# A fused GroupNorm, quantization and 1x1 convolution: five units kept on chip, a ring of five, twelve halved units

### What is the reference?

```python
# x: (16, 64, 256, 256) f32, weight: (64, 64, 1, 1)
def _gn(v, G=32, eps=1e-5):          # mean and variance over 2 channels x 256 x 256
    ...
    return ((g - m) / jnp.sqrt(s + eps)).reshape(v.shape)

def _act_quant(x):                   # one scale for the whole normalized tensor
    xc = jnp.clip(x, -8.0, 8.0)
    s = jnp.maximum(jnp.max(jnp.abs(xc)), 1e-8) / 127.0
    x_int = jnp.clip(jnp.round(xc / s), -127.0, 127.0)
    return x_int * s

def _weight_quant(w):                # ternary, one scale for each output channel
    s = jnp.maximum(jnp.mean(jnp.abs(w), axis=(1, 2, 3), keepdims=True), 1e-8)
    return jnp.clip(jnp.round(w / s), -1.0, 1.0) * s

out = x + conv1x1(_act_quant(_gn(x)), _weight_quant(weight))
```

### Which lines change?

KEPT goes from 4 to 5, so the ring has 5 slots; 11 units of SPLIT are read again, 6 of them ahead of the turn, and the fold slot is the fifth of these. HALVED_UNITS goes from 8 to 12, so there are 212 whole units of other batches and 24 half units. The sums of WHOLE are closed three columns before the last, its peaks, and the variances of both own batches, behind the last column; the square root of the own variances is taken there for both at once.

```diff
--- before.py
+++ after.py
@@ -34,8 +34,8 @@
 HALVED = 4
 BEHIND = 2
 PRODUCT_BUFS = 4
-KEPT = 4
-FOLD_SLOT_TURN = 5
+KEPT = 5
+FOLD_SLOT_TURN = 4
 SPLIT_EVERY = 8
 SPLIT_FROM = 16
 WHOLE_EVERY = 4
@@ -43,7 +43,7 @@
 CLOSED = (140, 180)
 HALF = UNIT // 2
 HALF_FOLD = FOLD // 2
-HALVED_UNITS = 8
+HALVED_UNITS = 12
 STATS = 135
 PITCH = UNIT + 256
 GROUPS_NORM = 32
@@ -91,13 +91,9 @@
 
 
     ended = [own_after["own", t, UNITS_OF - 1] + 1 for t in (SPLIT, WHOLE)]
-    closings = [(slice(0, CLOSED[0]), None), (slice(CLOSED[0], CLOSED[1]), None), (slice(CLOSED[1], N), None)]
-    closings = [(None, SPLIT), closings[0], closings[1], (None, WHOLE), closings[2]]
-    sums_after = {ended[t] + 1: t for t in (SPLIT, WHOLE)}
-    peaks_after = {ended[t] + 2: t for t in (SPLIT, WHOLE)}
-    std_after = {ended[t] + 6: t for t in (SPLIT, WHOLE)}
-    product_after = {(ended[t] + 3 if cols is None else cols.stop + 1): k for k, (cols, t) in enumerate(closings[:-1])}
-    assert list(product_after) == sorted(product_after) and ended[WHOLE] + 6 < N and ended[WHOLE] < UNITS
+    closings = [slice(0, CLOSED[0]), slice(CLOSED[0], CLOSED[1]), slice(CLOSED[1], N + OWN_BATCHES)]
+    product_after = {cols.stop + 1: k for k, cols in enumerate(closings[:-1])}
+    assert ended[SPLIT] + 2 < CLOSED[0] < WHOLE_FROM - 8 and ended[WHOLE] < UNITS
 
 
     squares = []
@@ -213,7 +209,7 @@
 
         OWN = slice(N, N + OWN_BATCHES)
         COLS = N + OWN_BATCHES
-        LATE_COLS = closings[-1][0]
+        LATE_COLS = closings[-1]
         neg_means = stage1(COLS)
         square_sums = stage1(COLS)
         peaks = stage1(COLS + 2)
@@ -290,10 +286,6 @@
         multiplied = sem("multiplied")
         combined = sem("combined")
 
-        def columns_of(k):
-            cols, t = closings[k]
-            return slice(N + t, N + t + 1) if cols is None else cols
-
         def width(u):
             return pieces[u][2].stop - pieces[u][2].start
 
@@ -406,7 +398,7 @@
             nc.scalar.activation(amax[:, 5:6], eps[:, :], ACT.Sqrt)
 
             def close_variances(k):
-                at = columns_of(k)
+                at = closings[k]
                 act.wait_ge(var_made, k + 1)
                 nc.scalar.activation(var_eps[:, at], var_ps[:, at], ACT.Identity,
                                      scale=-1.0, bias=eps[:, :]).then_inc(var_ready, 1)
@@ -460,11 +452,9 @@
                                          accum_out=square_sums[:, col]).then_inc(squared, 1)
                 if n - 1 in product_after:
                     close_variances(product_after[n - 1])
-                if n in std_after:
-                    t = std_after[n]
-                    act.wait_ge(own_var_ready, t + 1)
-                    nc.scalar.activation(std[:, t:t + 1], var_eps[:, N + t:N + t + 1], ACT.Sqrt).then_inc(std_guessed, 1)
             close_variances(len(closings) - 1)
+            act.wait_ge(own_var_ready, OWN_BATCHES)
+            nc.scalar.activation(std[:, :], var_eps[:, OWN], ACT.Sqrt).then_inc(std_guessed, 1)
             act.wait_ge(peak_ready, 1)
             nc.scalar.activation(amax[:, 1:2], amax[:, 0:1], ACT.Sqrt).then_inc(amax_guessed, 1)
 
@@ -536,24 +526,23 @@
                 one(own_max[:, at], own_max[:, at], own_min[:, at], None, ALU.max)
                 one(peaks[:, own_col], own_max[:, at], own_max[:, at], None, ALU.mult)
 
-            def over_variances(k):
-                at = columns_of(k)
-                dve.wait_ge(var_ready, k + 1)
-                if closings[k][0] is None:
-                    t = closings[k][1]
-                    nc.vector.tensor_scalar(var_eps[:, at], var_eps[:, at], shift_sq[:, t:t + 1], None,
+            def over_variances(at):
+                then(nc.vector.reciprocal(var_eps[:, at], var_eps[:, at]))
+                then(nc.vector.tensor_tensor(peaks[:, at], peaks[:, at], var_eps[:, at], ALU.mult))
+
+            def over_own_variances():
+
+                for t in range(OWN_BATCHES):
+                    own_col = slice(N + t, N + t + 1)
+                    nc.vector.tensor_scalar(var_eps[:, own_col], var_eps[:, own_col], shift_sq[:, t:t + 1], None,
                                             ALU.subtract).then_inc(own_var_ready, 1)
-                    dve.wait_ge(own_var_ready, t + 1)
-                    own_at = slice(t, t + 1)
-                    then(nc.vector.reciprocal(recip_own[:, own_at], var_eps[:, at]))
-                    one(peaks[:, at], peaks[:, at], recip_own[:, own_at], None, ALU.mult)
-                else:
-                    then(nc.vector.reciprocal(var_eps[:, at], var_eps[:, at]))
-                    then(nc.vector.tensor_tensor(peaks[:, at], peaks[:, at], var_eps[:, at], ALU.mult))
+                dve.wait_ge(own_var_ready, OWN_BATCHES)
+                then(nc.vector.reciprocal(recip_own[:, :], var_eps[:, OWN]))
+                then(nc.vector.tensor_tensor(peaks[:, OWN], peaks[:, OWN], recip_own[:, :], ALU.mult))
 
             def own_affine():
 
-                dve.wait_ge(std_guessed, OWN_BATCHES)
+                dve.wait_ge(std_guessed, 1)
                 then(nc.vector.reciprocal(recip_std[:, :], std[:, :]))
                 then(nc.vector.tensor_tensor(std[:, :], std[:, :], recip_own[:, :], ALU.mult))
                 then(nc.vector.tensor_tensor(std[:, :], std[:, :], recip_std[:, :], ALU.add))
@@ -566,16 +555,15 @@
                     dve.wait_ge(squared, squared_at[item])
                     nc.vector.tensor_reduce(peaks[:, n:n + 1], held(item) if n < UNITS else half_squares[n % 2], AX_X,
                                             ALU.max).then_inc(reduced, 1)
-                    if n in sums_after:
-                        own_sums(sums_after[n])
-                    if n in peaks_after:
-                        own_peaks(peaks_after[n])
+                    if n in (ended[SPLIT] + 1, N - 3):
+                        own_sums(WHOLE if n == N - 3 else SPLIT)
+                    if n == ended[SPLIT] + 2:
+                        own_peaks(SPLIT)
                     if n - 2 in product_after:
                         k = product_after[n - 2]
-                        over_variances(k)
-                        if closings[k][0] is not None:
-                            to = COLS + (k > 1)
-                            then(nc.vector.tensor_reduce(peaks[:, to:to + 1], peaks[:, columns_of(k)], AX_X, ALU.max))
+                        dve.wait_ge(var_ready, k + 1)
+                        over_variances(closings[k])
+                        then(nc.vector.tensor_reduce(peaks[:, COLS + k:COLS + k + 1], peaks[:, closings[k]], AX_X, ALU.max))
                 elif what == "mean":
                     n = item
                     dve.wait_ge(item_summed, at_item["half", n] + 1)
@@ -589,7 +577,11 @@
 
 
             dve.wait_ge(reduced, len(reduced_at))
-            over_variances(len(closings) - 1)
+
+            own_peaks(WHOLE)
+            dve.wait_ge(var_ready, len(closings))
+            over_own_variances()
+            over_variances(slice(LATE_COLS.start, N))
             nc.vector.tensor_reduce(largest[:, :], peaks[:, LATE_COLS.start:COLS + 2], AX_X, ALU.max).then_inc(rows_maxed, 1)
 
 
@@ -672,21 +664,18 @@
                 mm.then_inc(item_summed, 1)
                 if item[0] != "own" and item[1] in product_after:
                     k = product_after[item[1]]
-                    at, t = columns_of(k), closings[k][1]
-                    if t is None:
-
-                        pe.wait_ge(squared, squared_at["stream", at.stop - 1])
-                    else:
-
-                        pe.wait_ge(own_sq_summed, t + 1)
+                    at = closings[k]
+                    pe.wait_ge(squared, squared_at["stream", at.stop - 1])
                     if k > 0:
 
                         pe.wait_ge(var_ready, k)
-                    pe.matmul(var_ps[:, at], neg_mean if t is None else neg_mean_own, square_sums[:, at],
+                    pe.matmul(var_ps[:, at], neg_mean, square_sums[:, at],
                               start=True, stop=True).then_inc(var_made, 1)
 
             pe.wait_ge(squared, len(squares))
             pe.wait_ge(var_ready, len(closings) - 1)
+            pe.wait_ge(own_sq_summed, OWN_BATCHES)
+            pe.matmul(var_ps[:, OWN], neg_mean_own, square_sums[:, OWN], start=True, stop=True)
             unit_cols, half_cols = slice(LATE_COLS.start, UNITS), slice(UNITS, N)
             pe.matmul(var_ps[:, unit_cols], neg_mean, square_sums[:, unit_cols], start=True, stop=True)
             pe.matmul(var_ps[:, half_cols], neg_mean_half.broadcast_to([P, P]), square_sums[:, half_cols],
```

### What does the profiler show before the change?

One profiled execution on the slowest core, in us unless ns is written; L12 is line 12 of the kernel. 1 busy time (PEld: TensorE's weight loads), 2 busy tenths in 40 slices (PEclk: granted clock), 3 DMA queues, 4 the chain that ended last, 5 costly groups with the idle time before them and its releaser, 6 DMA issues.

```text
span 949.6 us, 9883 instructions; the slowest of 8 cores (941.9 to 949.6 us)
## 1 busy us (share of the span) xinstructions
PE 640.8 (67%) x2252; PEld 378.4 (40%) x2255; DVE 762.8 (80%) x503; ACT 719.3 (76%) x1044; POOL 642.1 (68%) x528
## 2 busy tenths in 40 slices
PE   3766767766777676777677776776777777566650
PEld 2444444444444454444444444444444446300000
DVE  2878877787787788787787798988988899799990
ACT  2969777887788788787788787877787788678860
POOL 4877878787787778888777888877788887200000
PEclk9999999999999999999999999999999998655555
DMA  9999999999999999999999999999999999999998
GB/s 276 331 332 335 338 333 337 337 337 336 336 336 338 338 335 333 340 339 339 338 337 339 340 334 340 338 340 335 335 342 338 322 273 318 333 332 333 348 353 285
DMA packets 45144, 315.26 MB, mean 332 GB/s; under 512 B 5152, under 2 KB 5152, under 8 KB 8224
## 3 DMA queue, kind: packets, MB, share of 16 engines
q1 hardware_dynamic: 44928, 314.59, 98.2%
q10 hardware_dynamic: 160, 0.03, 0.0%
HBM read 281.05 MB, written 33.55 MB: 331 GB/s over the span
## 4 chain that ended last, share of the span: by engine, by line
SPq 39%; DMA 32%; DVE 11%; issue 4%; PE 4%; ACT 4%; POOL 2%; DVEq 0%; ACTq 0%; POOLq 0%
SPq L340 39%; DMA slots<-others 31%; DVE slots L624 7%; PE product L670 3%; DVE levels L567 2%; ACT slots L459 2%; POOL slots L396 2%; DMA slots<-halves 1%; DVE levels L615 1%; PE product L706 1%; PE product L662 1%; ACT product L456 1%; ACT product L451 0%; ACT levels L478 0%; DVE stats L588 0%
## 5 line engine op out<-in xcount | busy, mean ns | idle before, releaser
L396 POOL TENSOR_TENSOR slots<-slots 128x512 f32<-128x512 f32 x512 | 640.2, 1273 | 170.6 <-DMA slots<-others 124.2
L670 PE MATMUL product<-slots,levels 128*128 128x256 f32 x1984 | 553.2, 405 | 217.5 <-POOL slots L396 185.2
L567 DVE TENSOR_REDUCE levels<-slots 128x1 f32<-128x2048 f32 x216 | 490.2, 2283 | 140.3 <-ACT slots L459 138.8
L670 PEld LDWEIGHTS product<-slots,levels 128*128 128x128 f32 x1984 | 347.6, 194 | 421.3 <-issue 390.5
L459 ACT ACTIVATE slots<-slots,levels 128x2048 f32<-128x2048 f32 x216 | 432.6, 2003 | 20.5 <-ACT product L456 0.7
L456 ACT ACTIVATE product<-product 128x256 f32<-128x256 f32 x216 | 79.3, 367 | 140.1 <-PE product L670 138.6
L588 DVE TENSOR_REDUCE stats<-slots 128x1 f32<-128x2048 f32 x64 | 145.5, 2276 | 0.0
L478 ACT ACTIVATE levels<-slots,stats 128x1024 int16<-128x1024 f32 (+1 forms) x66 | 79.4, 1213 | 18.5 <-PE product L706 17.2
L706 PE MATMUL product<-levels,w_lhsT 128*128 128x512 bf16 x125 | 63.7, 609 | 38.6 <-DVE levels L615 38.6
L624 DVE SCALAR_TENSOR_TENSOR slots<-product,stats,slots 128x1024 f32<-128x1024 f32 (+1 forms) x66 | 82.3, 1246 | 1.1 <-PE product L706 0.6
L419 ACT ACTIVATE product<-slots,stats 128x2048 f32<-128x2048 f32 x32 | 62.5, 1954 | 0.5 <-ACT product L428 0.2
(11 more groups left out here) (70 smaller groups left out, 37.6 us busy)
## 6 DMA issues: line engine op xcount, KB each, us to landing
slots<-others SPq DMA_DIRECT2D x216, 1024.0 KB, 33.7
slots<-own SPq DMA_DIRECT2D x44, 1024.0 KB, 33.0
out<-slots SPq DMA_DIRECT2D x28, 1024.0 KB, 25.0
slots<-halves SPq DMA_DIRECT2D x16, 512.0 KB, 9.6
out<-slots SPq DMA_DIRECT2D x8, 512.0 KB, 7.4
slots<-weight ACTq DMA_DIRECT2D x2, 16.0 KB, 7.7
```

The source lines that it names most:

```text
L396: pool.tensor_tensor(folded[i % 2][:, to:to + ADDED], held(item)[:, a:a + ADDED], held(item)[:, b:b + ADDED], ALU.add).then_inc(pair_folde ...
L567: nc.vector.tensor_reduce(peaks[:, n:n + 1], held(item) if n < UNITS else half_squares[n % 2], AX_X, ALU.max).then_inc(reduced, 1)
L670: mm = pe.matmul(to, sums, folded[i % 2][:, at:at + FOLD], start=opens and at == 0, stop=closes and at + FOLD == PAIRS * ADDED)
```

### What were the times without the change?

| | before |
|---|---|
| time, median of 3 | 949.62 us |
| the profiled execution's own time | 951.12 us |
| its span, slowest core | 949.6 us (cores: 941.9 to 949.6) |
| bytes moved by DMA on that core, mean rate | 315.26 MB, 332 GB/s |
| HBM read, written | 281.05 MB, 33.55 MB |
| busy: PE, DVE, ACT, POOL | 67%, 80%, 76%, 68% |
| reads of other units (1 MB), issue to landing | 216, median 33.7 us |
| reads of half units (0.5 MB) | 16, median 9.6 us |
| reads of own units (1 MB) | 44, median 33.0 us |
| stores of 1 MB | 28, median 25.0 us |

### Did it help?

The edit hardly moved the run time (+0.36%).

The changed kernel took 953.82 us (median of 10 runs, 951.65 to 956.10), beside 950.31 us for the kernel before on the same chip (10 runs, of which the 949.62 above is the median of three). The ratio is 1.0036, with a 95% interval of 1.0027 to 1.0045: about 3.4 us slower.

A forecast was written before the change was run, and what follows sets the result against it. The prediction took the kernel to be bound by its transfers, 315.26 MB in 949.6 us. Its terms, -3.1 + 2 + 1.5 = +0.4 us, were read as no change: 950.0 us, range 947.0 to 953.5.

The forecast's parts named there:

- one reload less: One 1 MB reload of the second batch removed, eleven in place of twelve: 3.1 us saved at about 335 GB/s.
- the shorter ring: While the last columns stream, five slots make the low-rate stretch start earlier and go deeper: a loss of 2 us.
- a thin queue at the turn: From statistics to output, 3.1 us less cover and 2.5 us more steps use up the spare: about 1.5 us lost.
- the halved units give part back: In the last columns' stream, half units from 212 on free their slots after the square, recovering part of the loss.
- The turn 2.5 us longer: Between last reduction and first store, own peaks (1.5 us) and four further small steps of some 0.25 us add 2.5 us.
- The cover of queued reloads exceeded the need by about 4 us: At the turn before the change, seven queued reloads (21.9 us) were estimated to last about 4 us beyond the need.
- strongest way to a slower time: Five slots keep the rate near 280 GB/s from 750 to 800 us and the turn empties the queue for 3 us: 953.5 us.

### Why was the prediction wrong?

The main cause of the measured 0.36% (950.31 to 953.82 us) is that the DMA queue runs empty at the turn from statistics to output, and that the engines then have gaps for some 20 us. In the 28 us that begin 4 us ahead of the first store the cores moved 8.08 MB, mean of eight, where they had moved 9.80; the missing 1.72 MB is 5.1 us at 337 GB/s. The queue holds the reloads of batch SPLIT that are issued ahead of the stores. They reached 4.4 us beyond the first store before the change; the change takes one of them away (3.1 us), makes the turn 2.4 us longer and lets its last column come up to 1.45 us later. Two further kernels point to the queued reloads and the length of the turn as what counts. With the ring of five and twelve halved units, but the small VectorE steps on the own batches left amid the stream, the kernel was level with before (1.0002), and twelve meaningless VectorE steps in the turn brought it to 1.0046 and the bytes at the turn from 9.08 to 8.23 MB. With the ring of six and the own steps behind the stream, taking one of seven reloads from ahead of the turn to behind it brought the ratio from 1.0012 to 1.0048 and the bytes from 8.85 to 7.93 MB. Each of these two comparisons lies on two chips, each kernel measured as a ratio to the kernel before on its own; a chip on which the turn costs more is not wholly ruled out as a part of the differences.

It is not that VectorE's work sets the end. Its last piece, by the last line of VectorE's timeline of each kernel (before, core 0, then after, core 1), ends 25.2 us ahead of the end of the span before and 22.7 us after:

```profile
923.08 1.28 DVE L624 SCALAR_TENSOR_TENSOR slots<-product,stats,slots 128x1024 f32<-128x1024 f32 x1 [0.18 <-PE product L706]
926.42 1.28 DVE L616 SCALAR_TENSOR_TENSOR slots<-product,stats,slots 128x1024 f32<-128x1024 f32 x1 [0.18 <-PE product L695]
```

The prediction was a sum of three terms, one reload less (-3.1 us), the shorter ring (+2) and a thin queue at the turn (+1.5), forecast as no change at 950.0 us with a range up to 953.5. Step by step:

- **One 1 MB reload less, 3.1 us saved.** Right in its bytes: 315.26 MB became 314.21 MB, and before and behind the turn the kernel is bound by its transfers, with a DMA share of 0.9 to 1.0.
- **The ring of five, 2 us lost in the stream.** About right. On the first chip the cores moved 24.79 MB each from 720 to 800 us where they had moved 25.08, which is 0.9 us; on another chip a kernel with six slots moved 25.6 MB and the changed one 24.7, which is 2.7 us. It was also right that the halved units give part back: with eight of them, the ring of five alone took 0.17% more than before, and with twelve 0.02%.
- **The turn 2.5 us longer.** Right: 12.1 us from the last square to the first store in place of 9.7. Left out beside it: the sums of WHOLE, moved to three columns before the end, also hold back the last column's mean, and ScalarE waited 1.45 us for it.
- **The cover of queued reloads exceeded the need by about 4 us.** An estimate without a working, but right in size: the first stores took 7.4 us to land before and 3.0 us after, so some 4.4 us of reloads stood ahead of them.
- **"3.1 and 2.5 eat that and leave about 1.5 us of thin queue."** This is the step that failed. The term was taken as a difference, cover minus need, as if the DMA engines lost only the time until the first store. The turn lost 5.1 us.

What the traces show in place of the 1.5 us has several parts. Against 337 GB/s, core 1 of the changed kernel lost about 1.4 us before its first store moved (120 GB/s from 829.35 to 831.60), 0.6 us while the half-size stores went out (321 GB/s to 844.65), and 1.4 us where the stores change from half units to whole ones (77 GB/s to 846.45); these are estimates from one core. Nor was 337 GB/s the right measure of what was lost. With reloads still queued, the kernel before ran at 370 and 353 GB/s from 830 to 850 us, and moved 9.80 MB in the 28 us where 337 GB/s gives 9.44; so 1.1 of the 5.1 us is speed above that rate which the changed kernel no longer had (272 and 299 GB/s in the same stretch).

The queue also does not refill by itself. VectorE finishes a piece of 512 KB each 1.53 us (eight steps from 839.45 to 851.66 us), which is 343 GB/s, while the engines move a store at some 380 to 440 GB/s in slices of 0.45 us and then have nothing. Only the late reloads, issued at 851.9 us, fill the queue. How much each part weighs in the 5.1 us was read from the trace and not tried apart.

The corrected sum for the first chip is -3.1 for the reload, +0.9 for the ring and +5.1 for the turn, +2.9 us, against 3.4 us measured (2.6 to 4.3 by the interval). The same sum does not come out on the other chip on which the changed kernel ran: -3.1, +2.7 and +5.2 make +4.8 us, and 2.3 us was measured (1.0 to 3.6). The kernel before was not traced there, so the last term borrows its 9.80 MB; which term is too large stays open.

The prediction's "strongest way to a slower time" named the emptied queue, with 3 us, and coupled it with a ring that keeps the stream at 280 GB/s from 750 to 800 us. The first of these came, and larger; of the second only part, as the changed kernel was back at 325 GB/s from 780 us.

The Trainium skill bears on this in "SBUF — State Buffer", section "The DMA setup-cost knee": every transfer pays roughly 2 us that do not scale with its bytes, beside the bytes at up to 436 GB/s. By it a lone 512 KB store would land in about 3.2 us (an estimate from that page); the traces agree, with 3.0 us after the change and when only the own steps were moved. In these traces such a time is hidden while reloads are queued ahead of a store (a DMA share of 1.00 and 1.01 from 830 to 850 us before) and shows as gaps when nothing is (0.67 and 0.74 after). And "HBM Reference", section "Specifications (TRN2)", states about 358 GB/s as a core's share when both cores of a pair stream: the long stretches here ran lower, at 331 to 343 GB/s, and the kernel before moved 370 GB/s from 830 to 840 us, a little over that share.

### What carries over to other kernels?

Where a transfer-bound kernel has a phase in which results must be waited for, the transfers queued ahead of it are a stock: count it in microseconds (the landing time of the first stores minus that of a store with nothing ahead), and do not price a shortfall at its own length alone if the producer behind it is hardly faster than the transfers. Here a shortfall put at 1.5 us went with 5.1 us of missing bytes, and even a kernel whose first stores still found 1.6 us of reloads ahead of them (4.6 us to land, against 3.0) moved 0.72 MB less at the turn than the kernel before did (9.08 MB against 9.80, traced on different chips). One slot less in a ring is charged twice, in the stream and in the stock, and small steps moved to the end of a phase can be free only as long as the stock lasts. Two changes that draw on the same stock need not add: moving the own steps cost 0.12% with seven reloads queued (0.03 to 0.21%), and with six 0.22% to 0.34%, by ratios from different chips. These intervals touch, so this is suggested and not shown.

### What did the hardware show that was not expected?

- With an empty queue, going from 512 KB to 1 MB stores left the engines idle or nearly so from about 844.7 to 846 us on core 1, at an unchanged pace of VectorE. That it is the change of size was read from the order of the steps and not tried by itself.
- A DMA share near 1 does not mean the full rate. In the stream's last part, with six slots turning over, the kernel before had a share of 0.98 at 302 GB/s from 780 to 800 us, and from 850 to 860 us, when the late reloads join the stores, it had 0.98 at 249 GB/s; elsewhere it ran at 337 GB/s with a share near 1.
- One and the same kernel took 942.88 us on one chip and 953.18 us on another, 1.1% apart, three times the effect studied; without a run of the kernel before on the same chip none of the ratios above could have been read.
